# TensorE's message step rotated to begin behind the gathers, a three-part message accumulator, and eight record reads in flight

## The diff under test

TensorE's message step is rotated: it begins with the group's gathers already handed out. It loads the addresses of the next group, transposes, works out the addresses of the next group's first four tiles, sums the messages of the group three behind, works out those of the other four, and hands out the next group's gathers. A loop iteration no longer begins with addresses that have not been worked out. The accumulator `macc` holds the three parts (and, in layer 0, the four type counts) side by side; GpSimd adds 192 (196) columns per half in one instruction instead of joining the parts first, and VectorE joins them once per layer, for all blocks. The metadata reads get eight buffers.

```diff
-        macc, at = carve(at, NB * REC)
+        macc, at = carve(at, NB * W3)
@@ buffers that share space with the message rings
+        mean_n, at = carve(at, NB * (HID + 1))
+        meta_in = rec_in[:]
+        for s in range(4):
+            t, at = carve(at if s else rings_at, GT * REC)
+            meta_in.append(t.rearrange("p (j w) -> p j w", w=REC))
@@ SyncE
-            with sp.Fori(0, QUADS) as i:
-                for u in range(4):
-                    sp.wait_ge(meta_kept, done(4 * i + u - 4))
-                    sp.dma_start(rec_in[u].rearrange("p j w -> p (j w)"),
...
+            def load_meta(g, u):
+                sp.wait_ge(meta_kept, done(g - 8))
+                sp.dma_start(meta_in[u].rearrange("p j w -> p (j w)"),
+                             recs_by_group[:, bass.ds(g, 1), :].rearrange("p a w -> p (a w)")
+                             ).then_inc(meta_loaded[u], 16)
+
+            with sp.Fori(0, NG // 8) as i:
+                for u in range(8):
+                    load_meta(8 * i + u, u)
+            for g in range(NG - NG % 8, NG):
+                load_meta(g, g % 8)
@@ GpSimd, add_sums
-                    pool.tensor_tensor(part[:, :, 0:HID], part[:, :, 0:HID], part[:, :, HID:2 * HID], ALU.add
-                                       ).then_inc(part_step, 1)
-                    pool.wait_ge(part_step, 3 * n + 1)
-                    pool.tensor_tensor(part[:, :, 0:HID], part[:, :, 0:HID], part[:, :, 2 * HID:K3], ALU.add
-                                       ).then_inc(part_step, 1)
+                    w = W3 if l == 0 else K3
                     for h in range(2):
-                        if l == 0:
-                            if h == 1:
-                                pool.wait_ge(part_step, 3 * n + 3)
-                            at = macc[:, bass.ds(to[h] + HID, R)]
-                            pool.tensor_tensor(at, at, part[:, h, K3:W3], ALU.add)
-                        pool.wait_ge(part_step, 3 * n + 2 + h)
-                        at = macc[:, bass.ds(to[h], HID)]
-                        pool.tensor_tensor(at, at, part[:, h, 0:HID], ALU.add
-                                           ).then_inc(part_step if h == 0 else added, 1)
+                        if h == 1:
+                            pool.wait_ge(part_step, n + 1)
+                        at = macc[:, bass.ds(to[h], w)]
+                        pool.tensor_tensor(at, at, part[:, h, 0:w], ALU.add).then_inc(part_step if h == 0 else added, 1)
@@ TensorE
+                def work_out(rows, dst_rows, tiles):
+
+                    for j in tiles:
+                        for ap in rows[j]:
+                            pe.lower_ap(ap)
+                        if dst_rows and j % HT == 0:
+                            pe.lower_ap(dst_rows[j // HT])
...
+                def gather_messages(g, u, i, rows, dst_rows):
+                    gather_ready(g, u, i)
+                    for j in range(GT):
+                        gather_tile(g, u % 4, j, rows, dst_rows)
+
+                def message_step(g, u, i, last=False):
+
+                    known = isinstance(g, int)
+                    if not last:
+                        load_places(g + 1, u + 1)
+                    turn_dst_hots(g, u)
+                    if not last:
+                        rows, dst_rows = offsets(u + 1)
+                        work_out(rows, dst_rows, range(HT))
+                    if not known or g >= LAG:
+                        sum_messages(g - LAG, (u + 4 - LAG) % 4)
+                    if not last:
+                        work_out(rows, dst_rows, range(HT, GT))
+                        gather_messages(g + 1, u + 1, i, rows, dst_rows)
+
+                if l < LAYERS:
+                    load_places(0, 0)
+                    gather_messages(0, 0, 0, *rows_of(0, False))
+                    for g in range(4):
+                        message_step(g, g, 0)
+                    with pe.Fori(1, QUADS - 1) as i:
+                        for u in range(4):
+                            message_step(4 * i + u, u, i)
+                    for g in range(NG - 4, NG):
+                        message_step(g, g % 4, 0, last=g == NG - 1)
...
@@ VectorE, after the last group of a message layer
-                    ins = dve.tensor_tensor(mean_n[:, :, 0:HID], macc_v[:, :, 0:HID],
+                    mean = mean_n[:, :, 0:HID]
+                    dve.tensor_scalar(mean_n[:, :, HID], deg[:, 0, :], 1.0, None, ALU.min)
+                    step(dve.tensor_tensor(mean, macc_v[:, :, 0:HID], macc_v[:, :, HID:2 * HID], ALU.add))
+                    step(dve.tensor_tensor(mean, mean, macc_v[:, :, 2 * HID:K3], ALU.add))
+                    ins = dve.tensor_tensor(mean, mean,
                                             deg[:, 2, :].unsqueeze(2).to_broadcast([P, NB, HID]), ALU.mult)
```

More of the change, by code:

```diff
@@ L209, in gnn_kernel @@
             rec_in.append(t.rearrange("p (j w) -> p j w", w=REC))
-        mean_n, at = carve(at, NB * (HID + 1))
-        mean_n = mean_n.rearrange("p (b w) -> p b w", b=NB)
-        macc, at = carve(at, NB * REC)
+        macc, at = carve(at, NB * W3)
         macc_v = macc.rearrange("p (b w) -> p b w", b=NB)
@@ L232, in gnn_kernel @@
         hidden, at = carve(at, NP, F32, HID)
+        mean_n, at = carve(at, NB * (HID + 1))
+        mean_n = mean_n.rearrange("p (b w) -> p b w", b=NB)
+        meta_in = rec_in[:]
+        for s in range(4):
+            t, at = carve(at if s else rings_at, GT * REC)
+            meta_in.append(t.rearrange("p (j w) -> p j w", w=REC))
+        assert at <= rings_at + 4 * GT * REC
         rows_sb, at = carve(at, TP * P, BF16)
@@ L319, in gnn_kernel @@
         rec_stored = [sem(f"rec_stored{s}") for s in range(2)]
-        meta_loaded = [sem(f"meta_loaded{s}") for s in range(4)]
+        meta_loaded = [sem(f"meta_loaded{s}") for s in range(8)]
         meta_kept = sem("meta_kept")
@@ L432, in _ @@
                 sp.wait_ge(rec_stored[s], 16 * GT * (EG // 2))
-            with sp.Fori(0, QUADS) as i:
-                for u in range(4):
-                    sp.wait_ge(meta_kept, done(4 * i + u - 4))
-                    sp.dma_start(rec_in[u].rearrange("p j w -> p (j w)"),
-                                 recs_by_group[:, bass.ds(4 * i + u, 1), :].rearrange("p a w -> p (a w)")
-                                 ).then_inc(meta_loaded[u], 16)
+            def load_meta(g, u):
[8 more added lines that the diff above has]
+                load_meta(g, g % 8)
             sp.wait_ge(rows_cast, TP // 2)
@@ L568, in add_sums @@
                     pool.load(regs, places[0:1, bass.ds(ROW * g + GT + 2, 2)])
-                    to = [pool.snap(reg, min_val=0, max_val=REC * (NB - 1)) for reg in regs]
+                    to = [pool.snap(reg, min_val=0, max_val=W3 * (NB - 1)) for reg in regs]
                     pool.wait_ge(acc_read, done(n))
@@ L611, in _ @@
                         m = (LAYERS + k) * NG + g
-                        steps = 3 * LAYERS * NG + k * NG + g
+                        steps = LAYERS * NG + k * NG + g
                         regs = [pool.alloc_register(f"acc_at{k}_{u}_{h}") for h in range(2)]
@@ L693, in _, with keep_meta @@
             split_terms(0)
[L695 to L699, removed]
+            def keep_meta(g, u, loads):
+                act.wait_ge(meta_loaded[u], 16 * loads)
+                act.copy(meta_t[:, bass.ds(GT * g, GT), :], meta_in[u][:, :, HID:REC]).then_inc(meta_kept, 1)
+            with act.Fori(0, NG // 8) as i:
+                for u in range(8):
+                    keep_meta(8 * i + u, u, i + 1)
+            for g in range(NG - NG % 8, NG):
+                keep_meta(g, g % 8, NG // 8 + 1)
             for r in range(TP // 2):
@@ L959, in gather_ready, with offsets @@
                     elif isinstance(g, int):
-                        pe.wait_ge(hots_loaded[u], 16 * (QUADS * (l - 1) + g // 4 + 1))
+                        pe.wait_ge(hots_loaded[g % 4], 16 * (QUADS * (l - 1) + g // 4 + 1))
                     else:
-                        pe.wait_ge(hots_loaded[u], 16 * (QUADS * (l - 1) + 1) + 16 * i)
-                def rows_of(u, ahead, l=l):
+                        pe.wait_ge(hots_loaded[u % 4], 16 * (QUADS * (l - 1) + 1 + u // 4) + 16 * i)
+                def offsets(u, l=l):
                     off = [pe.snap(r, min_val=0, max_val=SPAN * ROWW * (NS - 1)) for r in tile_regs[u % 2]]
@@ L971, in rows_of @@
                         dst_rows = [table_flat[:, bass.ds(o, K3)] for o in dst_off]
-                    if ahead:
[L973 to L978, removed]
+                    return rows, dst_rows
+                def work_out(rows, dst_rows, tiles):
[4 more added lines that the diff above has]
+                            pe.lower_ap(dst_rows[j // HT])
+                def rows_of(u, ahead):
+                    rows, dst_rows = offsets(u)
+                    if ahead:
+                        work_out(rows, dst_rows, range(GT))
```

(38 more changed lines are left out.)

## What the kernel has to compute

```python
# three message steps (L0)
msg = silu(concat([h[src], h[dst], edge_attr]) @ W1e + b1e) @ W2e + b2e
agg = segment_sum(msg, dst, n) / maximum(deg, 1)
h = h + silu(concat([h, agg]) @ W1n + b1n) @ W2n + b2n
# x = layernorm(x + h); then three relational layers (L1), relu after the first two
seg = edge_type * n + dst
agg = segment_sum(x[src], seg, R * n) / maximum(cnt, 1)
x = x @ root + b + einsum('rni,rio->no', agg, W)
# out = layernorm(x_in + x)
```

## Where the time went without the edit

| | |
|---|---|
| time, median of 2 runs | 5825.34 us (5824.2 to 5826.49) |
| profiled execution: own time / span | 5822.01 us / 5820.3 us |
| busy: PE, PEld, DVE, ACT, POOL | 4527.6, 3835.9, 4312.5, 2918.4, 3162.9 us |
| chain that ended last, by engine | DVE 25%, PE 23%, POOL 22%, issue 19%, DMA 4% |
| DMA issues of records (`arena<-recs`) | 592 of 272 KB, 3.6 us to landing |
| DMA issues of one-hots in layers 1 and 2 | 296 of 768 KB, 4.4 us to landing |

### Its profile

The page is one execution under the profiler, slowest core; times in us unless marked ns, Lnnn a source line. Parts: engine busy times, 40 slices in busy tenths (PEclk is TensorE's granted clock), DMA queues, the critical chain, the costliest instruction groups (busy, mean ns, idle before and its releaser), DMA issues.

```text
span 5820.3 us, 159662 instructions
## 1 busy us (share of the span) xinstructions
PE 4527.6 (78%) x44470; PEld 3835.9 (66%) x44471; DVE 4312.5 (74%) x9971; ACT 2918.4 (50%) x4551; POOL 3162.9 (54%) x4371
## 2 busy tenths in 40 slices
PE   3666666660577776888878887899999999999998
PEld 2444444440456554777757776699988999889997
DVE  6444444440799996777757776799988999699996
ACT  1111111112455554676756766566655666466663
POOL 1777777770577775666646666233332333233332
PEclk9995555555899998999999999899998999899997
DMA  8111111117899995777747776233322333233331
GB/s 308 29 29 29 29 29 29 29 28 249 296 302 304 303 303 181 248 253 252 250 166 251 254 251 227 78 121 123 123 90 94 121 121 122 76 112 120 122 123 49
DMA packets 336337, 905.20 MB, mean 156 GB/s; under 512 B 69006, under 2 KB 81634, under 8 KB 336281
## 3 DMA queue, kind: packets, MB, share of 16 engines
q1 hardware_dynamic: 295222, 875.81, 45.4%
q0 software_dynamic: 38400, 28.13, 2.7%
q10 hardware_dynamic: 2658, 0.51, 0.0%
HBM read 717.13 MB, written 186.28 MB: 155 GB/s over the span
## 4 chain that ended last, share of the span: by engine, by line
DVE 25%; PE 23%; POOL 22%; issue 19%; DMA 4%; another core or an unknown queue 2%; ACT 2%; DVEq 2%; POOLq 2%; SPq 0%; ACTq 0%
POOL recs L538 14%; DVE arena L1416 12%; DVE arena L1405 11%; PE gat L987 5%; PE sums L1013 4%; PE gat L988 4%; PE gat L990 3%; POOL arena L558 3%; DMA arena<-recs 2%; PE sums L999 2%; ACT arena L734 2%; PE gat L1107 1%; DMA recs<-arena 1%; POOL arena L573 1%
## 5 line engine op out<-in xcount | busy, mean ns | idle before, releaser
L987 PE MATMUL gat<-table,arena 128*128 x7104 | 1769.8, 249 | 354.7 <-DVE arena L1389 170.5
L1026 PE MATMUL sums<-arena 128*128 128x192 bf16 x14208 | 1752.9, 247 | 54.3 <-ACT arena L758 46.4
L988 PE MATMUL gat<-table,arena 128*128 x7104 | 1766.0, 249 | 0.0
L623 POOL TENSOR_TENSOR arena<-arena 128x256 f32 x888 | 741.1, 835 | 1204.0 <-DVE arena L1416 1124.8
L1026 PEld LDWEIGHTS sums<-arena 128*128 128x128 bf16 x14208 | 1192.8, 98 | 150.3 <-ACT arena L758 142.1
L1405 DVE TENSOR_SCALAR arena<-iota_s,meta_t 128x512 bf16<-128x512 int16 x3552 | 1204.6, 398 | 0.0
L538 POOL DMA_INDIRECT recs<-arena x800 | 951.3, 1189 | 368.7 <-issue 368.7
L987 PEld LDWEIGHTS gat<-table,arena 128*128 128x128 bf16 x7104 | 696.1, 98 | 515.6 <-issue 281.6
L758 ACT COPY arena<-sums 128x768 f32<-128x768 f32 x888 | 717.5, 808 | 408.2 <-POOL arena L623 407.8
L990 PE MATMUL gat<-table,arena 128*128 x3552 | 885.0, 249 | 0.0
L1416 DVE TENSOR_TENSOR arena<-arena 128x512 f32<-128x512 f32 x888 | 835.2, 941 | 26.9 <-ACT arena L758 26.2
(11 more groups left out here) (184 smaller groups left out, 6124.8 us busy)
## 6 DMA issues: line engine op xcount, KB each, us to landing
arena<-hots_d SPq DMA_DIRECT2D x296, 768.0 KB, 4.4
arena<-hots_d SPq DMA_DIRECT2D x444, 512.0 KB, 3.5
arena<-recs SPq DMA_DIRECT2D x592, 272.0 KB, 3.6
hots_d<-arena SPq DMA_DIRECT2D x148, 768.0 KB, 6.7
arena<-rows_d SPq DMA_DIRECT2D x148, 512.0 KB, 8.7
recs<-arena SPq DMA_DIRECT2D x1, 40256.0 KB, 111.2
recs<-arena POOLq DMA_INDIRECT x800, 2.9
arena<-in_edge_attr_dram SPq DMA_DIRECT2D x100, 62.5 KB
```

The lines of the kernel that those rows point to most:

```text
L623: pool.tensor_tensor(at, at, part[:, h, :, 0, :], ALU.add).then_inc(part_step if h == 0 else added, 1)
L987: pe.matmul(at, ohT[u][:, 0, tile], rows[j][0], start=True, stop=False)
L988: ins = pe.matmul(at, ohT[u][:, 1, tile], rows[j][1], start=False, stop=l >= LAYERS)
L1026: ins = pe.matmul(accp[h][:, 256 * r:256 * r + K3], oh4[u][:, t, r * P:(r + 1) * P], gb[u][:, t, :], start=t % HT == 0, stop=t % HT == HT - 1)
```

## A guess before measuring

The prediction took VectorE to bound layer 0 and TensorE layers 1 and 2. It summed 5825 - 172 (rotation) - 12 (reads) + 13 (mean) = 5654 and predicted 5655 us, range 5590 to 5745.

## On the chip

The kernel now needs 2.9% less time.

The changed kernel takes 5656.74 us (median of 2 runs, 5655.33 to 5658.15) against 5825.34 us: ratio 0.9711, 95% interval 0.9669 to 0.9752, 168.6 us less. The profiled execution took 5655.33 us, its span is 5653.6 us.

The account below looks back on a forecast made before the run.

Parts of the forecast that it names:

- the rotation of TensorE's step: Layers 1 and 2: 4.23 us per group falls to 3.65, 0.58 less over 296 groups, -172 us.
- the metadata reads: Record reads before the layers: DMA share 0.87 rising to about 0.95 shortens some 147 us by 12.
- layer 0: Message layer 0: set by VectorE, 48.53 of 50 us busy, DMA queues at 96%; shorter TensorE or GpSimd steps buy nothing.
- That step: Layers 1 and 2: address halves of about 0.7 us, each covered by 0.5 to 0.6 us of transposes or sums.
- the term: Layers 1 and 2: the 0.8 us bubble per group falls to about 0.25, giving 3.65 us per group.
- The 0.8: TensorE's weight loads: 47.0 us idle before gathers, 29.1 before sums, over about 95 groups; 0.8 us per group on issue.
- GpSimd's shorter sums: Message layers: GpSimd's shorter sums are off the path, so worth nothing.
- The mean's two additions: Mean of each layer: two additions over 1600 columns, 2.1 us each, +13 us for six.
- the forecast's way to a slower kernel: Half behind transposes opens a 0.3 us bubble per group, the old one stays: 5915 us; chance of slower 0.04.

## Review

### Why the total was right and three of its terms were not

The forecast was 5655 us; 5656.7 was measured. That the total came so near is luck, since errors cancel: the rotation of TensorE's step was over-rated by some 50 us, the metadata reads were under-rated by 28, and layer 0 gave 12 us where none was forecast.

**Main cause.** Most of the 168.6 us, 113.7 of the 166.7 by which the traced span shrank, came off message layers 1 and 2, where a group went from 4.23 to 3.81 us. That is TensorE's rotated step, with the three-part accumulator to let it run. The rotation alone took 80.9 us off the kernel; the accumulator alone took nothing off (5829.5 us); both were needed for another 47. The eight metadata reads gave 39.8 us of the span, and layer 0 12.0.

**Which part of the rotation.** The forecast put it down to the address work (the sequencer's loading and working out of the table addresses) being split, half of it covered by the transposes and half by the sums. That step failed. With the address work left in one piece the kernel took 5671.8 us, 15.0 us more, and only 7 of them in layers 1 and 2. What counted more was where the ten address registers are loaded. With that load also put back behind the transposes the kernel took 5737.0 us, 65.2 us more: TensorE's weight loads then idled 0.84 us ahead of every group's gathers, and 0.54 with the load ahead of the transposes. A reading that fits: with the load ahead, the sequencer hands out transposes and sums with nothing to stop it between, and the time that they take covers address work; before the change, the load stood between the two. The loop edge, where an iteration began with addresses not yet worked out, was the third piece: the edge group's gathers took 2.38 us instead of 1.92, with 1.07 us idle ahead of its sums. With only that put right, and the accumulator, layers 1 and 2 took 39 us less than before. Added one after another in this order, the edge with the accumulator, the load's place and the split make 39, 67 and 7 of the 113.7 us; in another order the shares may differ.

**The size of the term.** The forecast was 3.65 us per group, 0.8 us of idle time on issue falling to 0.25 beside an address load whose wait moves and stays. The 0.8 was put together wrongly. It held 0.49 us ahead of the gathers and 0.31 ahead of the sums; the second stands behind the address load, which was to stay, and most of it was at the loop edge (1.07 us in one group of four is 0.27). And it left out 0.20 us ahead of the gathers that the profile puts down to VectorE. The waits made 1.00 us per group in all and fell to 0.73, by 0.27 where the forecast had 0.55. What is left is 0.41 us ahead of the sums, which the half of the address work behind the transposes leaves uncovered, and 0.32 ahead of the transposes, behind the load. The edge's slower gathers gave 0.12 us per group besides. That TensorE, not VectorE or the DMA queues, sets layers 1 and 2 was right: in the changed kernel the chain from 2400 to 2800 us is TensorE and issue alone, with VectorE at 319.30 us busy of 400.

**The reads.** The forecast took DMA share 0.87 at 275 GB/s for nearly full and gave 12 us. With eight reads in flight alone the kernel took 5782.2 us, 44.0 less; the rate rose to 390 GB/s, at a share of 1.05. Four reads, 3.5 us each to landing, had set the rate. The share of 0.95 that the forecast had as its end is about that of layer 0, 0.96 at 304 GB/s, another mix of transfers.

**GpSimd and VectorE.** The forecast called layer 0 VectorE's (48.53 of 50 us busy), with GpSimd's shorter sums worth nothing. Before the change that was wrong: layer 0's chain ran through GpSimd, and leaving GpSimd's two joins out of the rotated kernel, with nothing in their place, took 83.3 us off it (814.0 to 730.7 us) and moved it to 333 GB/s, past the rate that had looked full. GpSimd's operations also held VectorE's up: the comparison of 32 columns took 1072 ns on average before, 593 after the change, 276 without joins. Which of the two, GpSimd's chain or the hold on VectorE, cost the 83.3 us is not shown. The change gained only 12 us of this. With the accumulator alone GpSimd was busy 419 us of 600 instead of 463, the chain went over to VectorE, and the layer got no shorter. In the changed kernel the chain of layer 0 is VectorE's, as the forecast had it, but with VectorE's instructions still held: GpSimd's two wider additions took 660 ns each, and VectorE's one-hot comparison (L1364 before, L1399 after) rose from 474 to 827 ns. The Trainium skill's "GPSIMD Engine Reference", section 1, "Specifications", says that GpSimd shares its SBUF interfaces with VectorE and contends with VectorE's instructions in a two-port mode or with two SBUF inputs. The trace agrees: the comparison and the subtraction, with both inputs in SBUF, stretch (0.18 to 1.07 us, 696 to 811 ns), while the additions that read the gathered rows from PSUM take 0.42 us in each kernel.

In layers 1 and 2 the joins are what makes the accumulator count once the rotation is in. With the rotation alone these layers took 638.0 and 638.3 us; with the joins left out, 623.8 and 620.8; in the changed kernel, 621.2 and 621.9. That the way is VectorE's subtraction is argued, not shown. It took 811 ns with the rotation alone and 696 in the changed kernel, which over 148 groups is 17.0 us where the layers differ by 16.7 and 16.3; and with the rotation alone TensorE's gathers waited 0.14 us per group for VectorE, some 20 us per layer, which the changed kernel does not. But without the joins it took 738 ns, by the same sum 10.8 us where 14.2 and 17.5 went. And with the address load put back it took 870 ns, and the chain there is TensorE's and issue alone: there nothing on the chain waited for it.

**What held.** The mean's two additions over 1600 columns took 1.83 us each against an estimate of 2.1. Of the forecast's way to a slower kernel one half came about: a new wait of 0.41 us did open behind the transposes, against 0.3 feared, but the old one ahead of the gathers did not stay.

**Open.** With the accumulator alone, layers 0 and 2 were 10.4 and 6.0 us longer in the profile, but that execution was the slowest of ten, 10.1 us above their median, so it is not shown that they got longer. Why the wait behind the address load comes in every second group alone is open too.

### What to carry to other kernels

Here a register load in TensorE's sequencer cost 65 us more between the eight transposes and the eight sums of a group than behind the 24 matmuls of its gathers, and splitting the address work gave 15: try the place of such a load before dividing the work behind it. Read an engine's busy share as its pace only when the chain of waits names that engine, and look there too for a tiny instruction with a long mean, such as the comparison of 32 columns at 1072 ns: another engine may be holding it. Before taking a DMA share below 1 for nearly full, count the equal transfers in flight: here four gave 275 GB/s and eight 389, and the share of another stage, with another mix, was no ceiling for them. When adding up waits on one engine, take in those that the profile puts down to another engine, and see when that engine had ended.

### What the hardware showed that was not expected

VectorE's comparison of 32 columns took 0.18 us with only a small GpSimd operation of 4 columns beside it, and 1.07 us beside one of 1.18 us, and it counted as busy throughout. The DMA share of the metadata reads was 0.87 at 275 GB/s and 1.05 at 389 GB/s: the time that packets took per byte fell by 15% ((1.05/389)/(0.87/275) = 0.85) as the rate rose.
